# Selective scan on one core: states turned back by accumulating transposes, with seven states turned, two multiplied on GpSimd and seven on VectorE

## The chip, the cores and the metric

The kernel runs on one core of a Trainium2 chip. The metric is the device time of one execution in microseconds, and the figure for a kernel is the median of its runs. Before the change it is 4896.74 us (three runs, 4896.57 to 4897.34). All other times in this document come from one profiled execution and its trace.

## The reference, cut to what matters

The program is two decoder layers on an input of 2 x 2048 x 512 in float32: a state-space mixer, a cross-attention and a quantised feed-forward in the first layer, then a selective scan, another cross-attention and an 8-bit matmul in the second. The change touches only the selective scan:

```python
def step(h, inp):
    u_t, dt_t, B_t, C_t = inp
    dA = jnp.exp(jnp.clip(dt_t[..., None] * A, -20.0, 0.0))
    dB_u = jnp.clip(dt_t[..., None] * B_t[:, None, :] * u_t[..., None], -10.0, 10.0)
    h = jnp.clip(h * dA + dB_u, -100.0, 100.0)
    y = jnp.einsum('bds,bs->bd', h, C_t)
    return (h, y)
```

There are 1024 channels and 16 states per channel. For each state the recurrence over time h = h * dA + dB_u runs by itself, and y is the sum over the 16 states of h times C, where C depends on time but not on the channel.

## The kernel before, in words

The program is a row of hand-written stages, each with one instruction stream per engine and semaphores between them; nothing reorders the streams. `scan_stage` (L2124) takes 4096 time columns (2 sequences of 2048) in 4 chunks of 1024 columns, and in each chunk 8 blocks of 128 channels. One chunk and one block is called a round here; there are 32 rounds, and each goes through the 16 states n = 0 to 15 in order. Within a round a "step" n is what an engine's loop does at that state. In rounds 0 to 7 and 16 to 23 a sequence begins and the scans start from 0; in the other 16 rounds they start from a carried column, `hc`.

For every state GpSimd multiplies B by dt*u (`products`, L2313, tile X, a ring of 4), ScalarE computes the decay exp(dt*A) into PSUM (`decay`, L2335, tile A, two halves), and VectorE scans (L2489). What is done with the scanned h depends on the state's kind:

- VectorE states (8 of them before: 1, 2, 5, 8, 11, 13, 14, 15): the scan overwrites A, VectorE multiplies it by C into Z (L2494), and TensorE adds Z to the sum `yp` in PSUM by a product with the identity (`add`, L2437, two matmuls of 512 columns).
- GpSimd states (`ON_POOL`, L2120: 4, 7, 10): the scan writes H, GpSimd multiplies by C into Z (`outputs`, L2320), and TensorE adds Z in the same way, two steps later.
- Turned states (`ON_PE`, L2121: 0, 3, 6, 9, 12): the scan writes H. TensorE turns H in two halves of four 128 x 128 blocks each into the one PSUM buffer `tp` (`turn` in the tensor stream, L2417), so that time lies on partitions and C is one number per partition. ScalarE copies each half to `hT` scaled by C (`turn` in the scalar stream, L2365). TensorE then turns `hT` back by a matmul against the identity that adds to `yp` (`fold`, L2424, eight blocks).

TensorE's step n does, in this order (L2449 to L2464): turn the first half of state n-1, turn the second half of n-2, fold n-3, add a GpSimd state n-2, one `gate` matmul (another product that shares the stage, L2446, 8 per round, at n = 0 to 3 and 8 to 11), and add state n if it is a VectorE state. ScalarE's step n does: the carried column of n (`carry`, L2347, a copy in the rounds that begin a sequence), the decay of n+2, after state 15 the copy of the finished sum to `yo` and its store (`store`, L2371), at n = 4 and 12 the copy of the gate product (`keep_z`, L2378), and then the half-turn copies of n-1 and n-2. So three single buffers tie TensorE to ScalarE: `tp` holds one half, `hT` one state (a half-turn copy waits, through `mm`, for the fold of the state before), and the store waits for the last add. The decay of n+2 stands in ScalarE's queue behind whatever half-turn copy came before it. H has three slots, given out in turn to the turned and GpSimd states (`slot`, L2206); a scan into a slot waits until the slot's last user has been turned or multiplied. Z has four.

SP loads B and C of a chunk as broadcasts to 128 partitions, 512 KB each (`load_b_c`, L2250); C is loaded only for states that are not turned.

Of the kernel before, what the change touches and what calls it, by code (L numbers as in the profile page):

```python
# [17 lines left out]
P = 128  # L18
# [2098 lines left out]
TC = 1024  # L2117


ON_POOL = (4, 7, 10)  # L2120
ON_PE = (0, 3, 6, 9, 12)  # L2121


def scan_stage(nc, keepA, flag, ident, win_t, dt_d, w_d, xd_d, xt_d, y_d, z_d):  # L2124
# [6 lines left out]
    CU = CB * NS  # L2131
    NP, NE = len(ON_POOL), len(ON_PE)
    ND, NZ = NS - NP - NE, NS - NE
    RX, RZ, RH = 4, 4, 3
    TQ = TC // P
    FIRST = min(n for n in range(NS) if n not in ON_POOL + ON_PE)
    with ExitStack() as ctx:
        s = Scope(nc, ctx, "sc")
        idn = s.sb("idn", [P, P])
# [5 lines left out]
        hT = s.sb("hT", [P, TQ, P])  # L2145
# [7 lines left out]
        yp = s.ps("yp", [P, TC])  # L2153
# [7 lines left out]
        bb = [s.sem(f"bb{n}") for n in range(NS)]  # L2161
        cc = [s.sem(f"cc{n}") for n in range(NS) if n not in ON_PE]
        din = [s.sem(f"din{n}") for n in range(2)]
# [4 lines left out]
        def place(k):  # L2168

            i, c, n = k // CU, k // NS % CB, k % NS  # L2170
            return i, c, n

        def on_pool(n):

            return n in ON_POOL

        def on_pe(n):

            return n in ON_PE

        def on_dve(n):

            return not (on_pool(n) or on_pe(n))

        def pooled(k):

            return k // NS * NP + sum(m < k % NS for m in ON_POOL)

        def turned(k):

            return k // NS * NE + sum(m < k % NS for m in ON_PE)

        def on_own(k):

            return k - pooled(k) - turned(k)

        def zed(k):

            return k - turned(k)

        def last_turned(k):

            same = [m for m in ON_PE if m < k % NS]
            return k // NS * NS + same[-1] if same else (k // NS - 1) * NS + ON_PE[-1]

        def slot(n):  # L2206

            return sorted(ON_POOL + ON_PE).index(n) % RH

        def same_slot(k):  # L2210

            users = [m for m in sorted(ON_POOL + ON_PE) if slot(m) == slot(k % NS)]
            p = users.index(k % NS) - 1
# [186 lines left out]
        @block.tensor  # L2400
        def _(pe):
            pe.wait_ge(cst, 17)

            def rows(i, k):

                pe.wait_ge(crd, 1 + (i + 1) * 16)
                pe.wait_ge(tc, 1 + turned(k) * TQ)
                for b in range(TQ):
                    nc.tensor.transpose(tp[:, b * NS:(b + 1) * NS], cr[:, b * P:(b + 1) * P], idn[0:NS, 0:NS]).then_inc(ctm, 1)

            def turn(k, h):

                pe.wait_ge(sn, 1 + k + 1)
                pe.wait_ge(tc, 1 + turned(k) * TQ + h * (TQ // 2))
                pe.wait_ge(ctk, 1 + min(NCH, 1 + (k + NS) // CU))
                for b in range(TQ // 2):
                    last = nc.tensor.transpose(tp[:, b * P:(b + 1) * P], H[:, slot(k % NS), h * TB + b * P:h * TB + (b + 1) * P], idn[:])  # L2417
                last.then_inc(te, 1)

            def fold(k):  # L2420

                pe.wait_ge(tc, 1 + turned(k) * TQ + TQ)
                for b in range(TQ):
                    last = nc.tensor.matmul(yp[:, b * P:(b + 1) * P], hT[:, b], idn[:], start=False, stop=False)  # L2424
                last.then_inc(mm, 1)

            def add(k):

                _, _, n = place(k)
                if on_pool(n):  # L2430
                    pe.wait_ge(cp, 1 + NP + pooled(k) + 1)
                else:
                    pe.wait_ge(cd, 1 + on_own(k) + 1)
                if n == FIRST:
                    pe.wait_ge(yev, 1 + k // NS)
                for e in range(TC // TB):
                    last = nc.tensor.matmul(yp[:, e * TB:(e + 1) * TB], idn[:], Z[:, zed(n) % RZ, e * TB:(e + 1) * TB], start=(n == FIRST), stop=(n == NS - 1))  # L2437
                last.then_inc(mm, 1)

            def gate(t, q):  # L2440

                pe.wait_ge(xin[q], 1 + (t // CB + 1) * 16)
                pe.wait_ge(wzi[q], 1 + (t + 1) * 16)
                if q == 0:
                    pe.wait_ge(zev, 1 + t)
                nc.tensor.matmul(zp[:], wz[:, q], xz[:, q], start=(q == 0), stop=(q == KD - 1)).then_inc(zm, 1)  # L2446

            rows(0, 0)
            for k in range(NU_):  # L2449
                i, c, n = place(k)  # L2450
                if n == 0 and c == CB - 1 and i + 1 < NCH:
                    rows(i + 1, k)
                if on_pe(n - 1):
                    turn(k - 1, 0)
                if on_pe(n - 2):
                    turn(k - 2, 1)
                if on_pe(n - 3):
                    fold(k - 3)
                if on_pool(n - 2):
                    add(k - 2)  # L2460
                if k % UZ < KD:
                    gate(k // UZ, k % UZ)
                if on_dve(n):
                    add(k)  # L2464
# [980 lines left out]
```

## Time and profile before

| | us |
|---|---|
| median of three runs | 4896.74 |
| profiled execution, span from first to last instruction | 4897.8 |
| scan stage, first scan to end of last product | 2532.75 to 4032.85 |
| a round that begins a sequence (1 to 7, 17 to 23) | 45.90 |
| a round that continues one (9 to 15 and most of 25 to 31) | 46.13 |

The profiled execution is known by its span, 1.1 us above the median of the runs; no other time is recorded for it. The scan stage is where the profile shows VectorE almost always busy, with GpSimd and TensorE not far below. A round's time is the distance between two scans of state 0 in VectorE's timeline. Averages over the span say little here, since the other stages have other limits; the timelines of one round are what counts.

### The profile page before, as it was taken

How to read it: one execution, taken by the hardware profiler on the slowest of the kernel's cores; microseconds unless marked ns; L12 is line 12 of the kernel's file. 1: busy time of each engine (PE TensorE's matmuls, PEld its weight loads, DVE VectorE, ACT ScalarE, POOL GpSimd, SP SyncE). 2: the span in 40 equal slices, each digit the busy share in tenths (PEclk: the TensorE clock that was granted, in tenths of full speed). 3: DMA queues.
4: the chain of work that ended last, by engine and by line, in shares of the span. 5: the costliest groups of instructions: out<-in, count | busy, mean ns of one | idle time of the engine just before them, and what ended most of it. 6: DMA issues, size and time to landing. Idle time of an engine off the chain costs nothing. (4 is left out here: it accounts for less than half of the span.)

```text
span 4897.8 us, 49536 instructions
## 1 busy us (share of the span) xinstructions
PE 4208.9 (86%) x16112; PEld 2393.5 (49%) x16120; DVE 3498.2 (71%) x3891; ACT 2223.7 (45%) x3966; POOL 2663.7 (54%) x1559
## 2 busy tenths in 40 slices
PE   8998987799999369979928888888888887988887
PEld 6776875444444124433315555555555553435554
DVE  5554438522377555559878999999999997955777
ACT  1211115322354721048746766666766664523433
POOL 4545965000033011028878999999999986632221
PEclk9999987699999689989969999999999999999999
DMA  3333235222377855435562151151251217720110
GB/s 108 96 92 80 79 103 169 88 101 105 129 284 278 322 220 206 154 123 184 190 217 75 61 185 61 61 175 66 66 171 66 69 42 256 279 86 9 35 35 35
DMA packets 365651, 631.95 MB, mean 129 GB/s; under 512 B 67431, under 2 KB 152840, under 8 KB 353363
## 3 DMA queue, kind: packets, MB, share of 16 engines
q1 hardware_dynamic: 327234, 585.22, 34.2%
q10 hardware_dynamic: 38160, 43.56, 2.5%
q8 instruction: 132, 2.16, 0.2%
q14 instruction: 125, 1.02, 0.1%
HBM read 400.53 MB, written 228.15 MB: 128 GB/s over the span
## 5 line engine op out<-in xcount | busy, mean ns | idle before, releaser
L2313 POOL TENSOR_TENSOR sc_X<-sc_Bm,sc_w 128x1024 f32<-128x1024 f32 x512 | 1193.3, 2368 | 101.0 <-DVE sc_A L2489 41.6
L2437 PE MATMUL sc_yp<-sc_Z,sc_idn 128*128 128x512 f32 x1408 | 674.9, 602 | 22.7 <-DVE sc_Z L2494 20.8
L1375 PE MATMUL ff_ps<-ffn_R,hand_w 128*128 128x512 f32 x1536 | 662.8, 594 | 0.7 <-ACT ffn_R L1414 0.7
L2335 ACT ACTIVATE sc_A<-sc_dt,keep_A 128x1024 f32<-128x1024 f32 x512 | 575.1, 1123 | 162.8 <-DVE sc_Z L2494 83.3
L1375 PEld LDWEIGHTS ff_ps<-ffn_R,hand_w 128*128 128x128 f32 x1536 | 292.0, 191 | 365.9 <-issue 364.4
L2365 ACT ACTIVATE sc_hT<-sc_tp,sc_ct 128x128 f32<-128x128 f32 x1280 | 362.8, 366 | 174.4 <-PE sc_tp L2417 173.3
L2437 PEld LDWEIGHTS sc_yp<-sc_Z,sc_idn 128*128 128x128 f32 x1408 | 248.5, 191 | 272.8 <-issue 209.6
L2424 PEld LDWEIGHTS sc_yp<-sc_idn,sc_hT 128*128 128x128 f32 x2560 | 306.6, 192 | 113.2 <-ACT sc_hT L2365 80.1
L2424 PE MATMUL sc_yp<-sc_idn,sc_hT 128*128 128x128 f32 x2560 | 317.8, 277 | 15.4 <-ACT sc_hT L2365 15.4
L2494 DVE TENSOR_TENSOR sc_Z<-sc_A,sc_Cm 128x1024 f32<-128x1024 f32 x256 | 313.5, 1224 | 8.8
L2489 DVE TENSOR_TENSOR_SCAN sc_A<-sc_A,sc_X 128x1024 f32<-128x1024 f32 x128 | 292.1, 2282 | 32.1 <-ACT sc_A L2335 27.7
L75 POOL TENSOR_TENSOR gp_pbd<-gp_r,ssm_msk 128x512 f32<-128x512 f32 x144 | 182.0, 1264 | 237.0 <-DVE gp_r L478 237.0
L2489 DVE TENSOR_TENSOR_SCAN sc_A<-sc_A,sc_hc,sc_X 128x1024 f32<-128x1024 f32 x128 | 299.6, 2341 | 2.8 <-ACT sc_A L2335 2.8
L2417 PE MATMUL sc_tp<-sc_idn,sc_H 128*128 128x128 f32 x1280 | 196.1, 276 | 118.6 <-DVE sc_A L2489 69.9
L2489 DVE TENSOR_TENSOR_SCAN sc_H<-sc_A,sc_X 128x1024 f32<-128x1024 f32 x128 | 287.3, 2274 | 11.7 <-POOL sc_X L2313 11.0
L2489 DVE TENSOR_TENSOR_SCAN sc_H<-sc_A,sc_hc,sc_X 128x1024 f32<-128x1024 f32 x128 | 295.1, 2336 | 0.1
L2446 PE MATMUL sc_zp<-sc_xz,sc_wz 128*128 128x512 f32 x512 | 266.0, 601 | 30.1 <-issue 18.2
L2417 PEld LDWEIGHTS sc_tp<-sc_idn,sc_H 128*128 128x128 f32 x1280 | 150.2, 141 | 285.0 <-issue 177.5
L1419 ACT ACTIVATE ff_o<-ff_ps,hand_scx 128x512 f32<-128x512 f32 x192 | 129.2, 683 | 336.4 <-PE ff_ps L1375 305.5
L2922 POOL TENSOR_TENSOR fi_pr<-fi_pr,fi_rp 128x1232 f32<-128x1232 f32 x32 | 72.0, 2249 | 369.5 <-DVE fi_rp L3189 369.5
L1505 DVE TENSOR_REDUCE ff_amg<-ff_o 128x1 f32<-128x512 f32 x96 | 65.7, 686 | 271.0 <-ACT ff_o L1419 270.9
L1767 PE MATMUL in_ps<-in_xt,in_win 128*128 128x512 f32 x512 | 241.3, 630 | 5.4 <-ACT in_xt L1815 5.4
(423 smaller groups left out, 8096.3 us busy)
## 6 DMA issues: line engine op xcount, KB each, us to landing
sc_Bm<-d_xd SPq DMA_DIRECT2D x64, 512.0 KB, 7.6
ffn_gate_d<-ff_o SPq DMA_DIRECT2D x96, 256.0 KB, 2.3
ffn_up_d<-ff_o SPq DMA_DIRECT2D x96, 256.0 KB, 6.2
ffn_g_d<-ff_z SPq DMA_DIRECT2D x24, 1024.0 KB, 6.4
ffn_R<-ffn_up_d SPq DMA_DIRECT2D x22, 1024.0 KB, 13.3
sc_Cm<-d_xd SPq DMA_DIRECT2D x44, 512.0 KB, 8.2
ffn_R<-ffn_g_d SPq DMA_DIRECT2D x19, 1024.0 KB, 10.5
hand_x<-d_x SPq DMA_DIRECT2D x16, 1024.0 KB, 7.2
```

The costliest lines, as they stand in the source:

```text
L75: return eng.tensor_tensor(out.rearrange("p g (c m) -> p g c m", m=16), packed.unsqueeze(2).broadcast_to([P, n, CH, 16]), mask.rearrange(" ...
L1375: last = nc.tensor.matmul(ps[:, 2 + t % 6], w[:, k, h * P:(h + 1) * P], xt[:, n, k], start=(k == 0), stop=(k == KD - 1))
L1767: last = nc.tensor.matmul(ps[:, r % 2], win[:, k, c * P:(c + 1) * P], xt[:, k], start=(k == 0), stop=(k == KD - 1))
L2313: nc.gpsimd.tensor_tensor(X[:, k % RX], Bm[:, n], w[:, j % 2], ALU.mult).then_inc(db, 1)
L2335: nc.scalar.activation(A[:, k % 2], dt[:, j % 2], ACT.Exp, scale=keepA[:, n:n + 1]).then_inc(ex, 1)
L2365: nc.scalar.activation(hT[:, q], tp[:, b * P:(b + 1) * P], ACT.Copy, scale=ct[:, i % 2, q, n:n + 1]).then_inc(tc, 1)
L2417: last = nc.tensor.transpose(tp[:, b * P:(b + 1) * P], H[:, slot(k % NS), h * TB + b * P:h * TB + (b + 1) * P], idn[:])
L2424: last = nc.tensor.matmul(yp[:, b * P:(b + 1) * P], hT[:, b], idn[:], start=False, stop=False)
L2437: last = nc.tensor.matmul(yp[:, e * TB:(e + 1) * TB], idn[:], Z[:, zed(n) % RZ, e * TB:(e + 1) * TB], start=(n == FIRST), stop=(n == NS - 1))
L2446: nc.tensor.matmul(zp[:], wz[:, q], xz[:, q], start=(q == 0), stop=(q == KD - 1)).then_inc(zm, 1)
L2489: nc.vector.tensor_tensor_scan(h, a, X[:, k % RX], 0.0 if first else hc[:, k % CU:k % CU + 1], ALU.mult, ALU.add).then_inc(sn, 1)
L2494: nc.vector.tensor_tensor(Z[:, zed(n) % RZ], a, Cm[:, ci(n)], ALU.mult).then_inc(cd, 1)
```

## The change

Two tables set which states are of which kind, and the fold's matmuls are issued as transposes that add to what stands in PSUM. Turned are now 0, 2, 4, 6, 8, 10, 12; GpSimd multiplies 5 and 11; VectorE multiplies 1, 3, 7, 9, 13, 14, 15. C is loaded for 9 states instead of 11.

```diff
-ON_POOL = (4, 7, 10)
-ON_PE = (0, 3, 6, 9, 12)
+ON_POOL = (5, 11)
+ON_PE = (0, 2, 4, 6, 8, 10, 12)
...
-                    last = nc.tensor.matmul(yp[:, b * P:(b + 1) * P], hT[:, b], idn[:], start=False, stop=False)
+                    last = nc.tensor.matmul(yp[:, b * P:(b + 1) * P], hT[:, b], idn[:], start=False, stop=False, is_transpose=True)
```

On TensorE, the middle of a round before, from the add of state 2 to the add of state 8 (L2417 turns, L2424 folds, L2437 adds, L2446 is the gate product; "x8" under L2417 is two halves in a row):

```order
L2437 MATMUL sc_yp<-sc_Z,sc_idn 128x512 x2
L2424 MATMUL sc_yp<-sc_idn,sc_hT 128x128 x8
L2446 MATMUL sc_zp<-sc_xz,sc_wz 128x512
L2417 MATMUL sc_tp<-sc_idn,sc_H 128x128 x8
L2437 MATMUL sc_yp<-sc_Z,sc_idn 128x512 x2
L2424 MATMUL sc_yp<-sc_idn,sc_hT 128x128 x8
L2437 MATMUL sc_yp<-sc_Z,sc_idn 128x512 x2
L2417 MATMUL sc_tp<-sc_idn,sc_H 128x128 x8
L2446 MATMUL sc_zp<-sc_xz,sc_wz 128x512
L2437 MATMUL sc_yp<-sc_Z,sc_idn 128x512 x2
```

The same stretch now, on the same engine, from the add of state 3 to the add of state 9:

```order
L2437 MATMUL sc_yp<-sc_Z,sc_idn 128x512 x2
L2417 MATMUL sc_tp<-sc_idn,sc_H 128x128 x8
L2424 MATMUL sc_yp<-sc_idn,sc_hT 128x128 x8
L2417 MATMUL sc_tp<-sc_idn,sc_H 128x128 x8
L2424 MATMUL sc_yp<-sc_idn,sc_hT 128x128 x8
L2437 MATMUL sc_yp<-sc_Z,sc_idn 128x512 x4
L2417 MATMUL sc_tp<-sc_idn,sc_H 128x128 x4
L2446 MATMUL sc_zp<-sc_xz,sc_wz 128x512
L2417 MATMUL sc_tp<-sc_idn,sc_H 128x128 x4
L2424 MATMUL sc_yp<-sc_idn,sc_hT 128x128 x8
L2446 MATMUL sc_zp<-sc_xz,sc_wz 128x512
L2437 MATMUL sc_yp<-sc_Z,sc_idn 128x512 x2
```

The adds of states 5 and 7 now stand together behind four half-turns and two folds, and the second half of state 6 stands behind them.

VectorE's order in steps 0 to 8 of a round before (the scan is listed as SCALAR_TENSOR_TENSOR; into sc_H for turned and GpSimd states):

```order
L2489 SCALAR_TENSOR_TENSOR sc_H<-sc_A,sc_X 128x1024
L2489 SCALAR_TENSOR_TENSOR sc_A<-sc_A,sc_X 128x1024
L2494 TENSOR_TENSOR sc_Z<-sc_A,sc_Cm 128x1024
L2489 SCALAR_TENSOR_TENSOR sc_A<-sc_A,sc_X 128x1024
L2494 TENSOR_TENSOR sc_Z<-sc_A,sc_Cm 128x1024
L2489 SCALAR_TENSOR_TENSOR sc_H<-sc_A,sc_X 128x1024 x2
L2489 SCALAR_TENSOR_TENSOR sc_A<-sc_A,sc_X 128x1024
L2494 TENSOR_TENSOR sc_Z<-sc_A,sc_Cm 128x1024
L2489 SCALAR_TENSOR_TENSOR sc_H<-sc_A,sc_X 128x1024 x2
L2489 SCALAR_TENSOR_TENSOR sc_A<-sc_A,sc_X 128x1024
L2494 TENSOR_TENSOR sc_Z<-sc_A,sc_Cm 128x1024
```

And now, on VectorE in the same steps:

```order
L2489 SCALAR_TENSOR_TENSOR sc_H<-sc_A,sc_X 128x1024
L2489 SCALAR_TENSOR_TENSOR sc_A<-sc_A,sc_X 128x1024
L2494 TENSOR_TENSOR sc_Z<-sc_A,sc_Cm 128x1024
L2489 SCALAR_TENSOR_TENSOR sc_H<-sc_A,sc_X 128x1024
L2489 SCALAR_TENSOR_TENSOR sc_A<-sc_A,sc_X 128x1024
L2494 TENSOR_TENSOR sc_Z<-sc_A,sc_Cm 128x1024
L2489 SCALAR_TENSOR_TENSOR sc_H<-sc_A,sc_X 128x1024 x3
L2489 SCALAR_TENSOR_TENSOR sc_A<-sc_A,sc_X 128x1024
L2494 TENSOR_TENSOR sc_Z<-sc_A,sc_Cm 128x1024
L2489 SCALAR_TENSOR_TENSOR sc_H<-sc_A,sc_X 128x1024
```

One product fewer stands in a round, and there are now two places, states 4 to 6 and 10 to 12, where three scans into H follow each other without a product between.

## Rows read from the trace of the kernel before

**Rows 1.** Waits of the scan stage: engine, line, releaser, us in total, times, longest.
```profile
DVE sc_A L2489 <- ACT sc_A L2335: 30.5, 20, 17.6
```

**Rows 2.** VectorE's timeline, a round that begins a sequence: start, us, [idle before].
```profile
2601.37 2.28 DVE L2489 TENSOR_TENSOR_SCAN sc_H<-sc_A,sc_X 128x1024 f32<-128x1024 f32 x1
2603.57 2.27 DVE L2489 TENSOR_TENSOR_SCAN sc_A<-sc_A,sc_X 128x1024 f32<-128x1024 f32 x1
...
2607.02 2.29 DVE L2489 TENSOR_TENSOR_SCAN sc_A<-sc_A,sc_X 128x1024 f32<-128x1024 f32 x1
...
2636.87 2.30 DVE L2489 TENSOR_TENSOR_SCAN sc_A<-sc_A,sc_X 128x1024 f32<-128x1024 f32 x1 [0.64 <-ACT sc_A L2335]
```

**Rows 3.** VectorE's timeline, a round that continues a sequence.
```profile
3015.30 2.34 DVE L2489 TENSOR_TENSOR_SCAN sc_H<-sc_A,sc_hc,sc_X 128x1024 f32<-128x1024 f32 x1
3017.56 2.33 DVE L2489 TENSOR_TENSOR_SCAN sc_A<-sc_A,sc_hc,sc_X 128x1024 f32<-128x1024 f32 x1
...
3021.07 2.35 DVE L2489 TENSOR_TENSOR_SCAN sc_A<-sc_A,sc_hc,sc_X 128x1024 f32<-128x1024 f32 x1
```

**Rows 4.** Whole rounds: us, busy PE, PEld, DVE, ACT, POOL, granted clock, DMA.
```profile
2774.56:2820.46 45.90, 40.88 (x181) 23.84 (x180) 44.99 (x24) 32.10 (x76) 44.10 (x20) 1.00 0.18 58
3015.30:3061.44 46.14, 40.95 (x182) 23.83 (x182) 45.86 (x26) 30.53 (x59) 44.05 (x20) 1.00 0.17 58
```

**Rows 5.** TensorE's timeline, steps 8 to 10 of round 4.
```profile
2767.13 1.95 PE L2424 MATMUL sc_yp<-sc_idn,sc_hT 128*128 128x128 f32 x16
2768.91 1.88 PE L2437 MATMUL sc_yp<-sc_Z,sc_idn 128*128 128x512 f32 x4
2770.63 1.02 PE L2446 MATMUL sc_zp<-sc_xz,sc_wz 128*128 128x512 f32 x2
2771.49 0.60 PE L2417 MATMUL sc_tp<-sc_idn,sc_H 128*128 128x128 f32 x4
2771.93 1.02 PE L2446 MATMUL sc_zp<-sc_xz,sc_wz 128*128 128x512 f32 x2
```

**Rows 6.** ScalarE's timeline, steps 10 and 11 of round 4, and a store.
```profile
2772.13 1.14 ACT L2365 ACTIVATE sc_hT<-sc_tp,sc_ct 128x128 f32<-128x128 f32 x4 [2.60 <-PE sc_tp L2417]
...
2773.41 1.12 ACT L2335 ACTIVATE sc_A<-sc_dt,keep_A 128x1024 f32<-128x1024 f32 x1
2774.47 1.12 ACT L2365 ACTIVATE sc_hT<-sc_tp,sc_ct 128x128 f32<-128x128 f32 x4
...
2787.93 1.01 ACT L2371 COPY sc_yo<-sc_yp 128x1024 f32<-128x1024 f32 x1 [1.48 <-PE sc_yp L2437]
...
2789.34 0.19 ACT L2347 COPY sc_hc<-sc_H 128x1 f32<-128x1 f32 x1 [0.40 <-ACT sc_yo L2371]
```

**Rows 7.** TensorE's timeline in round 26, where the granted clock fell.
```profile
3768.35 0.60 PE L2417 MATMUL sc_tp<-sc_idn,sc_H 128*128 128x128 f32 x4
3770.64 0.63 PE L2417 MATMUL sc_tp<-sc_idn,sc_H 128*128 128x128 f32 x4 [1.69 <-DVE sc_A L2489]
3771.40 3.68 PE L2437 MATMUL sc_yp<-sc_Z,sc_idn 128*128 128x512 f32 x4
```

**Rows 8.** A stretch with a lower granted clock, columns as in Rows 4.
```profile
3771.48:3774.89 3.41, 3.41 (x4) 1.38 (x5) 3.41 (x2) 3.19 (x6) 3.41 (x2) 0.50 0.00 0
```

**Rows 9.** VectorE later in round 26.
```profile
3790.52 2.36 DVE L2489 TENSOR_TENSOR_SCAN sc_A<-sc_A,sc_hc,sc_X 128x1024 f32<-128x1024 f32 x1 [0.91 <-ACT sc_A L2335]
```

**Rows 10.** A stretch of the last stage with transposes alone: TensorE's timeline.
```profile
4648.65 1.47 PE L2977 MATMUL fi_big<-keep_fi_idn,fi_pr 128*77 128x128 f32 x12
```

**Rows 11.** The same stretch, columns as in Rows 4.
```profile
4648.80:4652.10 3.30, 1.33 (x13) 1.09 (x11) 3.27 (x8) 1.41 (x2) 1.85 (x2) 1.00 0.00 0
```

**Rows 12.** The first round: a load of C, TensorE's and VectorE's long wait.
```profile
2557.45 1.05 SPq L2254 DMA_DIRECT2D sc_Cm<-d_xd  x1
2578.17 2.05 PE L2446 MATMUL sc_zp<-sc_xz,sc_wz 128*128 128x512 f32 x2 [18.15 <-issue]
2590.97 2.30 DVE L2489 TENSOR_TENSOR_SCAN sc_A<-sc_A,sc_X 128x1024 f32<-128x1024 f32 x1 [17.57 <-ACT sc_A L2335]
```

## The prediction

> **What bounds the kernel now.** I read three views: the waits of the scan stage, to see who makes VectorE wait; VectorE's timeline over whole rounds, for the pace; and the timelines of TensorE and ScalarE around the one wait that recurs. VectorE has 30.5 us of waits in the whole stage, all for ScalarE's decay; 17.6 are one wait in the first round [rows 1]. The rest of the time it works back to back, so its pace sets the stage: a scan into H holds it 2.20 us, a scan with its product 3.45 in a round that begins a sequence [rows 2], 2.26 and 3.51 in one that continues [rows 3]. Eight of each give 45.2 and 46.1; the measured rounds are 45.90 and 46.14 [rows 4], and the difference of 0.64 in the first kind is the wait before scan 13 [rows 2]. Such waits come in 14 rounds, 9.0 of the 12.9 us that lie outside the first round's long one; the other 4 are in four uneven rounds.
>
> The reader is to see what stands behind that wait: TensorE is in a queue of fold, add, gate (1.78, 1.72 and 0.86 from start to start) before it comes to the half-turn of state 9 at 2771.49 [rows 5]; ScalarE has been idle 2.60 us for it; its four copies then precede the decay that VectorE waits for [rows 6]. So just under VectorE's bound lies a ring: half-turn, half-turn copy, fold, next copy, decay.
>
> **What the change takes off VectorE.** One product per round becomes a plain scan into H: 3.45 - 2.20 = 1.25 us. Nine of 2.20 and seven of 3.455 give 43.9; nine of 2.25 and seven of 3.52 give 44.9. If nothing else were late, rounds would be 2.0 and 1.25 shorter.
>
> **GpSimd.** It loses one of 19 products a round, 44.1 x 18/19 = 41.8 us busy [rows 4], still under the new bound; state 5's and 11's outputs have over 2 us to spare before TensorE asks for them. Cost nothing.
>
> **TensorE.** Two adds go (2 x 1.72). A fold is now eight transposes. The trace has no transpose that adds; the half-turn beside it (four blocks of the same size in 0.44 [rows 5]) is the nearest row and gives 0.87 a fold, the old fold gives 1.78 as upper end. I take 0.87. Two more states are turned, each 0.87 for turning and 0.87 for folding. Work in a round was 11 x 1.72 + 5 x (1.78 + 0.87) + 8 x 0.86 = 39 us and becomes 9 x 1.72 + 7 x 1.74 + 8 x 0.86 = 34.5. What counts is where it stands.
>
> **The ring in the new order.** I step through one beginning round from its scan 0 (time 0), with decays at 1.06, half-turn copies at 1.0 (1.14 to their end), the carried copy 0.1 to 0.25, and 0.2 from a half-turn's last issue to its use [rows 5, 6].
> - To scan 9 (23.5) all decays are in time. State 4's second half is copied by 21.4; then TensorE turns state 6 (0.43), folds 4 (0.86), adds 5 and 7 (3.44), and turns the second half of 6 only at 26.2. ScalarE copies it from 26.85 to 27.99, and decay 11 ends at 29.2, where scan 11 was due at 29.15.
> - The first half of 8 waits for the fold of 6, copied by 30.7; decay 12 ends at 31.8. The gate and add of 9 hold TensorE to 31.9, so 8's second half is turned at 32.5. Scan 12 needs that H slot and starts at 32.6; due was 31.3. Decay 13 comes behind that half's copy, ends at 34.8: scan 13 is 1.30 late.
> - At the end: 10's copy ends at 39.1, then TensorE has the first half of 12, fold 10, adds 11 and 13, the second half of 12, add 14, fold 12 and add 15 in line, to 48.7. The store copy starts at 48.9; store and next carried copy are 1.41 apart [rows 6]; decay 2 of the next round ends at 51.5, where scan 2 was due at 50.8: 0.68 late.
>
> So the round is 43.9 + 1.30 + 0.68 = 45.88, against 45.90: the gain on VectorE is given back to the ring. The same steps in a continuing round (no carried copies, longer scans) leave scan 13 late by 0.5 and scan 2 by 0.25: 44.9 + 0.75 = 45.65, against 46.14. Without anything more: 15 x 0.02 + 16 x 0.48 = 8 us gained, and 4 in the uneven rounds.
>
> **First round.** TensorE's 18.15 us wait is for a gate's weights, which SP issues behind all loads of B and C [rows 12]. Two loads of C fewer, over 1.05 us each in that queue, bring them some 3 us forward: 3 gained (0 to 8).
>
> **The clock.** In the trace the granted clock is 1.00 in ordinary rounds [rows 4]. Twice, in rounds 26 and 27, it fell to 0.50 (1.2 GHz) for 3.41 us, the first of them here [rows 8]. What TensorE had done before: two half-turns in 3.05 us, with 1.69 idle [rows 7]. An add then took 3.68 instead of 1.88, 1.8 lost [rows 7, 5], and VectorE waited 0.91 later in the round [rows 9]. Every continuing round of before has such a thin stretch between 3 and 5, and 2 of 16 fell.
> The new order has two thinner ones in every round. From the add of 3 (14.3) to that of 5 (22.75) TensorE has 3.4 us of work in 8.5, and only one half-turn between 17.9 and 21.5. From the gate at 35.9 to the fold of 10 at 39.6 it has 0.86 in 3.7. So I expect the clock to fall far more often: at each place in a bit under every second round, 0.85 falls a round (an estimate; ends 2/32 as before and 2). After the first place come adds 5 and 7, after the second the line that ends in the store. Both stand on the ring, which has no slack left, so of 1.7 us lost I pass 1.55 on to VectorE. 31 x 0.85 x 1.55 = 41 us.
>
> The Trainium skill ("TensorE: Matmul & The Clock Gate", Part 4: PE-mode transpose) says that transposes do not count as work for that gate. By it both places would fall in every round, 31 x 2 x 1.55 = 96. The trace speaks against it: twelve transposes alone, after which TensorE idles, had the clock at 1.00 [rows 10, 11].
>
> **The sum.** -8 - 4 - 3 + 41 = +26 us on the profiled execution's span of 4897.8; the median lies 1.1 under it, so 4896.7 + 26 = 4923.
>
> **Rivals.**
> 1. The clock holds. For it: every thin stretch but two of before kept it at 1.00. Against: those were half as long. Then 4896.7 - 15 = 4882.
> 2. The ring has slack that I miss and VectorE alone bounds: 15 x 2.0 + 16 x 1.25 + 4 + 3 = 57, so 4840. For it: VectorE is the engine at 45 of 45.9 us [rows 4]. Against: the ring already showed through in 14 rounds with five turned states.
> 3. The clock falls at both places in every round: 4896.7 - 15 + 96 = 4978. It is decided by whether the transposes there keep the clock up; the change ceases to gain at 15 / 48 = 0.31 falls a round.
> 4. The fold is not shortened by being a transpose (1.78). Folds 4, 6, 10 and 12 stand on the ring: 4 x 0.91 x 31 = 113, so about 4995 with the clock kept up by the longer folds. Nothing in the trace excludes it.
>
> **How the numbers follow.** Forecast 0.58, its own range 4901 to 4944 (0.4 to 1.3 falls a round, 48 us for one in every round). Rival 1: 0.20; rival 2: 0.07; rival 3: 0.11; rival 4: 0.04. The range of 8 in 10, 4875 to 4955, takes in rival 1 and the lower part of the way to rival 3; it leaves out rivals 2, 4 and the rest of 3. About 0.2% (10 us) is what a measurement can tell from no change. Slower by more: 0.49 of the forecast, 3 and 4, 0.64. Faster: rival 2 and most of rival 1, with a little of the forecast, 0.24. Within: 0.12.
>
> **What will show it.** Right: L2424 transposes eight per state with half the old time per fold; rounds around 45.5 to 47.5 and uneven, no longer one number; VectorE waiting before scans 11 to 13 and scan 2, for ScalarE; granted clock below 0.97 over the stage, in stretches that begin near scans 8 and 13. Wrong: even rounds of 43.9 and 44.9 (rival 2), even rounds of 45.6 to 45.9 with clock 1.00 (rival 1), rounds over 48.5 (rivals 3, 4), or a wait for GpSimd, which I put at nothing.

## The result and the profile after

| | us |
|---|---|
| before, median of four runs | 4897.04 (4896.57 to 4900.83) |
| changed kernel, median of four runs | 4950.82 (4947.99 to 4952.80) |
| ratio to before, 95% interval | 1.0105 [1.0092, 1.0118] |
| profiled execution of the changed kernel, span | 4946.2 |

The change costs 54 us: slower as forecast and inside the range of 8 in 10 (4875 to 4955), but twice the forecast's 26 and above the forecast's own range (4901 to 4944). The profiled spans differ by 48.4 (the profiled execution was the fastest of the four), and that splits cleanly. Rounds 1 to 31 of the scan stage, up to the start of VectorE's last product, run from 2592.27 to 4075.8, 1483.5 us against 1430.2 before: +53.3. The first round ends 9.1 us earlier than before (2592.27 against 2601.37), and what follows the scan stage takes 4.2 more.

First the whole stage, a round that begins a sequence, one that continues one, and a stretch of 3.4 us; columns as in [rows 4].

```profile
2592.00:4076.00 1484.00, 1182.98 (x5109) 687.51 (x5108) 1378.19 (x714) 1088.77 (x2568) 1290.69 (x555) 0.96 0.25 86
2640.23:2688.18 47.95, 37.97 (x166) 22.42 (x164) 44.05 (x24) 36.00 (x91) 41.89 (x19) 0.96 0.17 57
3120.71:3168.39 47.68, 38.23 (x165) 22.07 (x164) 44.92 (x24) 34.36 (x76) 41.94 (x19) 0.96 0.17 56
2682.43:2685.84 3.41, 3.41 (x14) 2.75 (x13) 3.38 (x3) 1.93 (x6) 3.41 (x2) 0.50 0.45 114
```

Rounds take 47.95 and 47.68 where [rows 4] show 45.90 and 46.14. VectorE's own work is down to 44.05 and 44.92, so 3.9 and 2.8 us of each round are waits. The granted clock is 0.96 over the stage, where before the stage's row read:

```profile
2601.00:4033.00 1432.00, 1270.73 (x5613) 744.26 (x5612) 1409.64 (x745) 968.79 (x2072) 1358.63 (x586) 1.00 0.27 91
```

The last of the four rows above is one fall to 0.50 (1.2 GHz). There are 32 of them in rounds 1 to 31, each 3.41 us long, and 27 of the 31 distances between them are 47.78 or 47.79 us: about one a round.

VectorE's waits in the scan stage (columns as in [rows 1], where one wait for ScalarE made up most of 30.5 us):

```profile
DVE sc_H L2489 <- ACT sc_A L2335: 45.0, 50, 2.1
DVE sc_H L2489 <- PE sc_tp L2417: 41.8, 21, 16.2
DVE sc_H L2489 <- POOL sc_X L2313: 20.6, 13, 10.9
DVE sc_A L2489 <- ACT sc_A L2335: 18.8, 20, 1.2
```

The longest waits, 10.9 and 16.2, belong to the first round; the rest recurs. The 0.8 that the profile puts on GpSimd before scan 12 in continuing rounds are not GpSimd's: in round 10 the product for that scan ends 4.97 us before the scan starts, and the half-turn that frees its H slot is issued 0.79 before it. VectorE's timeline of round 2, with all its waits (columns as in [rows 2]):

```profile
2640.23 2.28 DVE L2489 TENSOR_TENSOR_SCAN sc_H<-sc_A,sc_X 128x1024 f32<-128x1024 f32 x1
2643.73 2.30 DVE L2489 TENSOR_TENSOR_SCAN sc_A<-sc_A,sc_X 128x1024 f32<-128x1024 f32 x1 [1.23 <-ACT sc_A L2335]
...
2648.27 2.29 DVE L2489 TENSOR_TENSOR_SCAN sc_H<-sc_A,sc_X 128x1024 f32<-128x1024 f32 x1 [0.98 <-ACT sc_A L2335]
...
2672.07 2.29 DVE L2489 TENSOR_TENSOR_SCAN sc_H<-sc_A,sc_X 128x1024 f32<-128x1024 f32 x1 [0.21 <-ACT sc_A L2335]
...
2675.60 2.29 DVE L2489 TENSOR_TENSOR_SCAN sc_H<-sc_A,sc_X 128x1024 f32<-128x1024 f32 x1 [1.24 <-PE sc_tp L2417]
```

Four scans are late: 1, 2, 11 and 12, in the places forecast (11 to 13 and 2), and scan 1 on top. TensorE's timeline of the same round shows why (columns as in [rows 5]; the last two rows are from round 12, a continuing one):

```profile
2664.69 1.04 PE L2424 MATMUL sc_yp<-sc_idn,sc_hT 128*128 128x128 f32 x8
2665.56 3.60 PE L2437 MATMUL sc_yp<-sc_Z,sc_idn 128*128 128x512 f32 x8
2678.01 1.02 PE L2446 MATMUL sc_zp<-sc_xz,sc_wz 128*128 128x512 f32 x2
2679.50 0.63 PE L2417 MATMUL sc_tp<-sc_idn,sc_H 128*128 128x128 f32 x4 [0.47 <-issue]
2682.16 0.85 PE L2417 MATMUL sc_tp<-sc_idn,sc_H 128*128 128x128 f32 x4 [2.03 <-issue]
2682.80 1.92 PE L2424 MATMUL sc_yp<-sc_idn,sc_hT 128*128 128x128 f32 x8
2684.50 4.27 PE L2437 MATMUL sc_yp<-sc_Z,sc_idn 128*128 128x512 f32 x8
```
```profile
3143.00 1.68 PE L2424 MATMUL sc_yp<-sc_idn,sc_hT 128*128 128x128 f32 x8
3144.47 4.68 PE L2437 MATMUL sc_yp<-sc_Z,sc_idn 128*128 128x512 f32 x8
```

Between the end of the gate at 2679.03 and the next half-turn at 2682.16 TensorE does one half-turn and idles 0.47 and 2.03 us around it. The clock falls at 2682.43, just before the line fold 10, adds 11 and 13 begins. Its two adds take 4.27 where the two in the second row, at the full clock, took 3.60. The line ends in the store, and ScalarE's copies of the next round come behind the store:

```profile
2693.56 1.01 ACT L2371 COPY sc_yo<-sc_yp 128x1024 f32<-128x1024 f32 x1 [1.91 <-PE sc_yp L2437]
2694.97 0.19 ACT L2347 COPY sc_hc<-sc_H 128x1 f32<-128x1 f32 x1 [0.40 <-ACT sc_yo L2371]
```

In round 12 the fall comes at the other place of the forecast, before adds 5 and 7, which then take 4.68. Nearly every round has its fall at one place or the other, in long runs: before adds 5 and 7 in rounds 4 to 7 and 11 to 18, before the store in 1 to 3, 7 to 9 and 18 to 31. Only rounds 7 and 18, where the place changes, have both, and round 10 has none. The first place lies 22.4 to 24.8 us after scan 0, near scan 8 as forecast; the second lies 41.8 to 43.3 us after it, behind scan 14 and later than the forecast's scan 13. Round 4 (49.62), which pays for its own fall and for the one before round 3's store, is the only one that pays for two.

### The profile page after: what moved, and what is told of

Its sections match the earlier page's. It is cut to its first block and busy times, and to the rows that moved or that the text cites. A ratio compares the mean times of both kernels' runs of the same rounds, so it can differ in the third digit from the quotient of the medians.

```text
span 4946.2 us, 49158 instructions
## 1 busy us (share of the span) xinstructions
PE 4117.2 (83%) x15600; PEld 2335.1 (47%) x15608; DVE 3466.0 (70%) x3859; ACT 2347.1 (47%) x4478; POOL 2592.6 (52%) x1527
## 5 line engine op out<-in xcount | busy, mean ns | idle before, releaser
L2365 ACT ACTIVATE sc_hT<-sc_tp,sc_ct 128x128 f32<-128x128 f32 x1792 | 512.0, 372 | 282.0 <-PE sc_tp L2417 156.7
L2437 PE MATMUL sc_yp<-sc_Z,sc_idn 128*128 128x512 f32 x1152 | 569.8, 629 | 2.7 <-DVE sc_Z L2494 2.7
L2417 PE MATMUL sc_tp<-sc_idn,sc_H 128*128 128x128 f32 x1792 | 279.3, 279 | 308.5 <-issue 184.9
L2417 PEld LDWEIGHTS sc_tp<-sc_idn,sc_H 128*128 128x128 f32 x1792 | 201.9, 141 | 549.1 <-issue 354.2
L2489 DVE TENSOR_TENSOR_SCAN sc_H<-sc_A,sc_X 128x1024 f32<-128x1024 f32 x144 | 325.7, 2279 | 74.0 <-PE sc_tp L2417 34.7
L2489 DVE TENSOR_TENSOR_SCAN sc_H<-sc_A,sc_hc,sc_X 128x1024 f32<-128x1024 f32 x144 | 333.2, 2339 | 33.6 <-ACT sc_A L2335 17.5
L2437 PEld LDWEIGHTS sc_yp<-sc_Z,sc_idn 128*128 128x128 f32 x1152 | 225.4, 206 | 244.1 <-issue 225.1
L2494 DVE TENSOR_TENSOR sc_Z<-sc_A,sc_Cm 128x1024 f32<-128x1024 f32 x224 | 274.3, 1224 | 7.7
L2446 PE MATMUL sc_zp<-sc_xz,sc_wz 128*128 128x512 f32 x512 | 265.5, 601 | 15.2 <-issue 14.3
L2489 DVE TENSOR_TENSOR_SCAN sc_A<-sc_A,sc_hc,sc_X 128x1024 f32<-128x1024 f32 x112 | 262.1, 2340 | 7.7 <-ACT sc_A L2335 7.7
L2424 PE MATMUL sc_yp<-sc_idn,sc_hT 128*128 128x128 f32 x1792 | 253.2, 288 | 0.0
L484 DVE STREAM_TRANSPOSE gp_tbd<-gp_pbd 128x512 f32<-128x512 f32 x160 | 113.3, 709 | 178.4 <-POOL gp_pbd L75 178.3
```

The source lines that it names most:

```text
L2365: nc.scalar.activation(hT[:, q], tp[:, b * P:(b + 1) * P], ACT.Copy, scale=ct[:, i % 2, q, n:n + 1]).then_inc(tc, 1)
L2489: nc.vector.tensor_tensor_scan(h, a, X[:, k % RX], 0.0 if first else hc[:, k % CU:k % CU + 1], ALU.mult, ALU.add).then_inc(sn, 1)
L2494: nc.vector.tensor_tensor(Z[:, zed(n) % RZ], a, Cm[:, ci(n)], ALU.mult).then_inc(cd, 1)
```

## The experiments

Two theories stand against each other for the 54 us. **Clock:** falls at the two thin places (the stretches of a round in which TensorE has little to do) cost about 1.7 a round, and without them the changed kernel is where the one before is. **Ring:** seven turned states make the ring half-turn, copy, fold, copy, decay too long by itself, and the falls are incidental. All runs are compared with runs of the kernel before on the same chip (medians 4900.6 to 4902.8 there).

| kernel | median (range) | ratio to before | rounds, beginning / continuing |
|---|---|---|---|
| old states, fold as transpose | 4885.62 (4881.41 to 4888.46) | 0.9969 [0.9957, 0.9982] | 45.16 / 46.13 |
| new states, fold as product | 5117.78 (5109.92 to 5122.84) | 1.0444 [1.0426, 1.0461] | 52.2 / 51.9 and more |
| changed, kept busy in the thin places | 4895.14 (4891.22 to 4899.30) | 0.9987 [0.9978, 0.9997] | 46.24 / 46.00 |
| changed, gates moved there | 4852.05 (4846.65 to 4857.71) | 0.9895 [0.9878, 0.9911] | 44.47 / 44.85 and more |
| gates moved, kept busy | 4842.41 (4840.33 to 4847.89) | 0.9883 [0.9866, 0.9899] | 44.47 / 44.85 |
| the same with four H slots | 4841.70 (4840.89 to 4844.84) | 0.9881 [0.9864, 0.9897] | the same |
| changed, kept busy elsewhere | 5063.05 (5061.83 to 5064.61) | 1.0332 [1.0315, 1.0349] | 51.2 / 51.1 and more |
| changed, kept busy by transposes | 4895.01 (4891.12 to 4897.06) | 0.9985 [0.9975, 0.9995] | 46.24 / 46.00 |

### The two parts of the change alone

Only the fold changed, in the states of before:

```diff
-last = nc.tensor.matmul(yp[...], hT[:, b], idn[:], start=False, stop=False)
+last = nc.tensor.matmul(yp[...], hT[:, b], idn[:], start=False, stop=False, is_transpose=True)
```

> The old tables of states (five turned, three on GpSimd, eight on VectorE), only the fold issued as transposes that add. Theory (the ring and the clock): the fold takes half the time, the recurring 0.64 us wait before scan 13 in the rounds that begin a sequence goes (15 x 0.64 = 10 us), but the thin stretch between states 3 and 5 becomes emptier, so the clock falls in more rounds, each for about 0.9 us: 4895 us (4880 to 4912). Rival A (transposes that add are what is slow): L2424 per fold not under 1.5 us and the time over 4910.

Measured 4885.62, 15 us faster. The time fits; the price put on a fall does not. Two rounds of this kernel, columns as in [rows 4]: the first without a fall, the second with one.

```profile
2641.74:2686.91 45.17, 37.30 (x143) 18.93 (x140) 44.89 (x26) 32.26 (x75) 44.07 (x20) 1.00 0.18 59
2777.22:2822.38 45.16, 38.12 (x143) 19.91 (x140) 44.88 (x26) 32.15 (x75) 44.06 (x20) 0.96 0.18 60
```

Both take the same time, VectorE's bound of 45.2. Inside the second round the fall lies here:

```profile
2793.83:2797.24 3.41, 3.41 (x8) 1.83 (x8) 3.41 (x3) 2.88 (x8) 3.41 (x2) 0.50 0.09 31
```
```profile
2793.69 0.97 PE L2417 MATMUL sc_tp<-sc_idn,sc_H 128*128 128x128 f32 x4 [2.37 <-DVE sc_A L2489]
2794.45 3.27 PE L2437 MATMUL sc_yp<-sc_Z,sc_idn 128*128 128x512 f32 x4
```

There are 18 falls in rounds 1 to 31, and all rounds but 8, 16 and 24, the first of a chunk, are 45.16 or 46.13 long whether they have one or not: the shorter folds left TensorE slack, and a fall eats slack first. The 0.64 wait before scan 13 [rows 2] is gone in every round.

The other part alone, the new tables with the fold left as a product:

```diff
-ON_POOL = (4, 7, 10)
-ON_PE = (0, 3, 6, 9, 12)
+ON_POOL = (5, 11)
+ON_PE = (0, 2, 4, 6, 8, 10, 12)
```

> The new tables of states, the fold as a matmul as before (1.78 us). Theory: folds 4, 6, 10 and 12 stand on the ring, 4 x 0.91 us a round more than the changed kernel without its falls of the clock, and fewer falls since TensorE has more to do in the thin stretches: about 5010 us (4985 to 5050), and the granted clock higher than in the changed kernel. Rival A (transposes that add are slow or cost the clock by themselves): at or under 4950.

A miss: 5117.78, above the range. The falls are fewer, as expected: 15 in rounds 1 to 31. A continuing round without one:

```profile
3075.86:3127.77 51.91, 42.67 (x221) 27.60 (x220) 45.10 (x24) 34.16 (x75) 41.97 (x19) 1.00 0.16 52
```

Set against the 46.00 of the round without falls below, the fold as a product costs 5.9 a round. Four folds on the ring make 4 x 0.91 = 3.6, seven make 6.4: by this sum nearly every fold lies on the ring, not four; which of them do was not followed in the trace. So in this order of states it is the transposing that makes seven turned states bearable, and the ring, not VectorE, sets the pace.

### Taking the falls away

The changed kernel, with matmuls that nobody reads put into the thin places:

```diff
+def keep_busy(t):
+    pe.wait_ge(zev, 1 + t + 1)
+    for b in range(TB // P):
+        nc.tensor.matmul(zp[:, b*P:(b+1)*P], idn[:], idn[:], start=True, stop=True)
...
+if n in (4, 5, 6, 12):
+    keep_busy(k // UZ)
```

> The changed kernel, and in steps 4, 5, 6 and 12 of each round TensorE does four more products of the identity with itself (128 columns each, about 0.9 us) into the gate's PSUM tile while that is free; their output is read by nobody. TensorE gets 3.5 us more work a round, placed where it idles. Theory (the clock): granted clock 1.00 over the scan stage, rounds of 46.2 and 46.0 us instead of 47.95 and 47.69, 4898 us (4888 to 4912). Rival B (the ring by itself is that slow, the falls of the clock cost nothing): 4950 or more. Rival C (transposes don't keep the clock up, so a little more work doesn't either): falls remain, 4940 or more.

Measured 4895.14. TensorE is busy 2.5 us longer in a round and the kernel is 55 us faster than the changed one. The stage, and a round of each kind:

```profile
2592.50:4024.00 1431.50, 1258.37 (x6099) 772.51 (x6098) 1375.33 (x713) 1089.32 (x2567) 1289.40 (x555) 1.00 0.27 89
2638.90:2685.15 46.25, 40.48 (x197) 24.85 (x196) 43.95 (x25) 36.04 (x93) 41.84 (x19) 1.00 0.17 58
3008.91:3054.90 45.99, 40.50 (x197) 24.86 (x196) 44.81 (x24) 34.33 (x76) 41.84 (x19) 1.00 0.17 58
```

One fall is left in 31 rounds (round 23, 47.93 us), the clock reads 1.00, and the rounds are nearly even. The extra products do not lengthen the ring by themselves: wherever no fall had come before, VectorE's waits in the changed kernel are the same to 0.02 us (0.21 and 1.24 before scans 11 and 12 of round 2, 0.63 before scan 2 of round 5, against 0.19, 1.24 and 0.63 in round 2 here). Where round 2 of the changed kernel had the line at half the clock, the same line is now (L2452 are the extra products):

```profile
2678.04 1.16 PE L2452 MATMUL sc_zp<-sc_idn 128*128 128x128 f32 x8 [0.94 <-ACT sc_zo L2378]
2679.12 0.63 PE L2417 MATMUL sc_tp<-sc_idn,sc_H 128*128 128x128 f32 x4
2679.59 1.04 PE L2424 MATMUL sc_yp<-sc_idn,sc_hT 128*128 128x128 f32 x8
2680.46 3.60 PE L2437 MATMUL sc_yp<-sc_Z,sc_idn 128*128 128x512 f32 x8
```

The fold is back from 1.92 to 1.04 and its adds from 4.27 to 3.60. The control puts as many products elsewhere:

```diff
-if n in (4, 5, 6, 12):
+if n in (7, 13, 14, 15):
```

> Control to the run in which TensorE was kept busy: the changed kernel with the same four extra groups of products a round, but in steps 7, 13, 14 and 15, where TensorE has a queue, and not in the thin stretches at 4 to 6 and 12. Theory: the falls remain, about one a round, and the extra work of some 0.9 us a group stands on the ring, so rounds grow by 1.5 to 3.5 us: 5000 to 5060 us. Rival (any extra work keeps the clock up, or the gain of that run had another cause): under 4950 with the clock at 1.00.

Measured 5063.05, 3 us above what was expected. Its rounds 2 and 5:

```profile
2642.24:2693.49 51.25, 41.29 (x197) 26.08 (x196) 44.05 (x24) 35.97 (x91) 41.91 (x19) 0.97 0.15 52
2795.91:2847.11 51.20, 41.24 (x197) 26.08 (x196) 44.05 (x24) 35.97 (x91) 41.90 (x19) 0.97 0.15 52
```

The falls stay (35 in rounds 1 to 31), so it is the place of the extra work and not its amount that holds the clock. How the 3.3 us by which these rounds are longer than the changed kernel's divide over the products that now stand in front of the store was not taken apart.

Does work that only transposes hold the clock as well? The Trainium skill ("TensorE: Matmul & The Clock Gate", Part 4: PE-mode transpose) says that transposes do not count as work for the clock gate in the way that products do; by that the clock would fall at both places, as in rival 3. The same places, filled with transposes:

```diff
-for b in range(TB // P):
-    nc.tensor.matmul(zp[:, b*P:(b+1)*P], idn[:], idn[:], start=True, stop=True)
+for b in range(2 * TB // P):
+    nc.tensor.transpose(zp[:, b % 4 * P:(b % 4 + 1) * P], idn[:], idn[:])
```

> The changed kernel with the extra work of the kept-busy run in the same places (steps 4, 5, 6 and 12), but as eight transposes of the identity a step (about 0.87 us) instead of four products, into the same free tile, read by nobody. TensorE then does nothing but transposes in the two thin stretches. Theory (a float32 transpose keeps the clock up as a product does): clock at 1.00, rounds of 46.2 and 46.0 us, 4895 us (4888 to 4905). Rival C (transposes don't count for the clock, as the Trainium skill's page says): about one fall a round or more stays, 4940 us or more.

Measured 4895.01, the same as with products, and the same clock:

```profile
2592.50:4024.00 1431.50, 1257.69 (x6102) 761.78 (x6101) 1376.10 (x713) 1089.67 (x2568) 1290.89 (x555) 1.00 0.27 89
```

In round 2 of this run TensorE does nothing but transposes from 2655.02 to 2663.53, 8.5 us, and the adds behind them take 3.60. Here the Trainium skill and the measurement differ, and the measurement decides: the clock reads 1.00, so in these places float32 transposes keep the clock up.

### Taking the ring's load away

The gates hang on nothing that the scan does and can stand elsewhere. They go from steps 0 to 3 and 8 to 11 into the thin places, the copies and loads that belong to them follow (TensorE's part of the edit):

```diff
-if k % UZ < KD:
-    gate(k // UZ, k % UZ)
+GATES = {4: (0, (0, 1)), 5: (0, (2,)), 6: (0, (3,)), 10: (1, (0,)), 11: (1, (1,)), 12: (1, (2, 3))}
+if n in GATES:
+    for q in GATES[n][1]:
+        gate(2 * (k // NS) + GATES[n][0], q)
```

> The changed kernel with the gate products (L2446) taken out of steps 0 to 3 and 8 to 11 and put at steps 4, 4, 5, 6 and 10, 11, 12, 12, their copy by ScalarE at steps 7 and 14 instead of 4 and 12. Same work in all. Theory: the clock holds, and TensorE comes to the half-turns of 6 and 8 up to 1.7 us earlier, so rounds of 44.5 to 45.0 and 45.0 to 45.4 us: 4850 us (4840 to 4870). Rival B (the ring alone, falls cost nothing): the falls go but the time stays over 4890. Rival D (a gate in steps 4 to 6 delays the half-turns of 4): no better than 4898.

Measured 4852.05: the size came as expected, but the clock did not hold, so that is in part luck. A beginning and a continuing round without cost, and a continuing one that a fall of three times the usual length made 2.2 longer:

```profile
2767.20:2811.67 44.47, 36.38 (x165) 20.84 (x164) 43.84 (x24) 36.15 (x92) 41.86 (x19) 1.00 0.18 60
3084.64:3129.49 44.85, 37.68 (x167) 21.91 (x166) 44.61 (x25) 34.77 (x75) 41.82 (x19) 0.96 0.19 59
2992.78:3039.79 47.01, 39.72 (x165) 23.45 (x164) 44.89 (x25) 34.60 (x75) 42.27 (x19) 0.89 0.18 56
```

A shorter ring and a clock that holds are two gains, not one. The ring's lateness is nearly gone (44.47 and 44.85 against VectorE's 43.9 and 44.9; beginning rounds still wait 0.2 before scans 2 and 12), but the falls moved along, 25 of them, nearly all to the steps that the gates left (5 to 7 us after scan 0). There is more slack behind them, so most cost nothing; eleven rounds are 0.7 to 2.2 longer than in the next kernel, 16 us in all. The trace is of the slowest of the four runs (4857.71). The expectation below counts twelve rounds and 17 us, which takes in some length that the next kernel has too. Products in those steps,

```diff
+if n in (0, 1, 2):
+    keep_busy(2 * (k // NS) - 1)
```

> The kernel with the gates moved, and in steps 0, 1 and 2 of each round, which the gates have left empty, four products of the identity with itself into the gate's free PSUM tile, read by nobody. In the run with the gates moved the clock still fell in 25 rounds, 5 to 7 us after scan 0; most cost under 0.3 us, but twelve rounds were 0.3 to 2.2 us longer, 17 us in all. Theory (the clock): the falls go, all rounds 44.2 to 44.5 and 44.85 us, 4835 us (4826 to 4848). Rival (those rounds are long for another reason): 4850 or more.

take all but one away: 4842.41, 1.2% under the kernel before. It was expected at 4835 and landed inside its range; between the medians the falls gave 10 us.

```profile
2989.37:3034.22 44.85, 39.16 (x191) 23.76 (x189) 44.60 (x25) 34.74 (x75) 41.85 (x19) 1.00 0.20 59
```

VectorE's 44.60 busy us stand in 44.85: the continuing rounds are back at VectorE's bound, the beginning ones (44.47) 0.5 above it.

Last, the wait that the changed kernel shows before scan 12, for a half-turn that frees an H slot (41.8 us in the waits above). Is the slot itself the limit?

```diff
-RX, RZ, RH = 4, 4, 3
+RX, RZ, RH = 4, 4, 4
```

> The same with four H slots instead of three, so that scan 12 no longer waits until state 8 is turned. Theory: scan 13's decay is due no earlier, so what scan 12 gains scan 13 waits: within 5 us of the run beside it. Rival (the slot is what the ring hangs on): 8 us faster or more (31 rounds by 0.27), with rounds of 43.9 to 44.1 us at a sequence's begin.

4841.70 against 4842.41: no difference, but in that order of gates the slot was no limit to begin with. Without the fourth slot VectorE's waits in rounds 1 to 31 are 6.8 us for ScalarE's decays and 0.5 for GpSimd, and none for a half-turn. So the run does not answer the question for the changed kernel, where the wait is 1.24 us long and the slot was not tried. There scan 13's decay ends 0.13 us before scan 13 starts in round 3 and 0.26 in round 10; as an estimate from these, a fourth slot alone would give no more than that a round.

## Why the prediction was right in direction and short in size

- **Before: two readings too short.** The 30.5 us are VectorE's waits for ScalarE, not all its waits: 15.2 more are for GpSimd, nearly all in the first round. Besides the 14 regular ones, the short waits for ScalarE lie in five uneven rounds, not four (8, 16, 24, 26 and 27). Neither changes the sum.
- **Fold: right.** Eight transposes that add took 0.87 from the first one's start to the add behind them (2664.69 to 2665.56 in round 2), as taken from the half-turn. The end at 1.78 (rival 4) is out for the size, though its price was put too low: 5.9 a round, not 3.6.
- **VectorE's share: right.** 44.05 and 44.92 busy against 43.9 and 44.9. **GpSimd: right.** 41.89 against 41.8, and no recurring wait that is its own (the 0.8 before scan 12 is a half-turn's, as shown above).
- **Ring: right in place, too small.** Without falls the rounds are 46.24 and 46.00 where 45.88 and 45.65 were worked out. In the even rounds of the kept-busy kernel scans 11 and 12 are late by 0.27 and 1.32 in a beginning round (1.30 was expected for the two together), scan 2 by 0.71 (0.68 expected); in a continuing one scan 12 is late by 0.88 and scan 2 by 0.23 (0.5 and 0.25). Each of these is the idle time and some 0.08 that a scan loses by not starting behind another. The shortfall lies on the way to scan 12, as its half-turn and the scan (L2497 there) show in that kernel, in a round that starts at 2638.90 and of whose waits 0.71 come before:

```profile
2671.76 0.60 PE L2417 MATMUL sc_tp<-sc_idn,sc_H 128*128 128x128 f32 x4
```
```profile
2672.57 2.29 DVE L2497 TENSOR_TENSOR_SCAN sc_H<-sc_A,sc_X 128x1024 f32<-128x1024 f32 x1 [1.23 <-PE sc_tp L2417]
```

  The half-turn's issue stands at 32.15 when the 0.71 are taken off, where 31.9 was stepped to, and 0.81 pass from there to the scan where 0.7 had been taken. The step "so the round is 45.88: the gain on VectorE is given back to the ring" is what failed first: the -8 - 4 of the sum was about -0.5 (1431.4 us in rounds 1 to 31 of the kept-busy kernel, of which its one fall is 1.7, against 1430.2 before). That is 11.5 of the 24.3 us which these rounds lie above the forecast's +29.
- **Falls: right in kind, too few.** 0.85 a round at 1.55 made 41. Measured: 32 falls that a scan of these rounds feels (the one before round 0's store counts, the last one, 4 us before the stage's end, does not), against one in the kept-busy kernel. 1483.5 - 1431.4 = 52.1 us lie between the two, 1.68 for each of the 31 by which they differ. All 32 make 53.8, and that is the other 12.8. Half the clock for 3.41 us takes an estimated 1.7 from a TensorE that is never idle in it, and VectorE gets nearly all of it; 0.13 too much was kept back.
- **"At each place in a bit under every second round": near by accident of the mean, wrong in the picture.** The profiled execution has one fall a round, in long runs at the same place, so the rounds are nearly even (47.95 and 47.69) and not uneven as forecast.
- **First round: too small.** The gates' matmuls started at 2571.60 instead of 2578.17; 3.4 of that is that the stage's first scan itself came earlier (2529.36 against 2532.75), and 3.2 are left for the shorter queue of loads, about what the prediction had counted. The round ended 9.1 earlier instead of 3. The other runs show how loose this split is: with the new tables, and nothing changed ahead of the stage, its first scan came at 2527.65 to 2532.37, and the gates' matmuls 42.25 to 44.51 after it with nine loads of C, against 44.95 and 45.42 in the two kernels with eleven. So the earlier first scan is within what differs from run to run, and the loads are worth 0.4 to 3.2.
- **Later stages** took 4.2 more; nothing had been counted there, and its cause stays open. So +26 becomes 26 + 11.5 + 12.8 - 6.1 + 4.2 = 48.4.
- **Rivals.** Rival 1 (the clock holds, 4882) was the right description of what the falls hide, as the kept-busy kernel shows, with 4895 as its true size. Rival 2 (VectorE's bound, 4840) needs the gates moved. Then the time is 4842, though beginning rounds take 44.47 and not 43.9; the first round made up for that, 57.7 long against 68.6 before, where the rival had 3 us, so it is in part luck that the number comes out. Rival 3 (both places in every round) is out twice: two rounds of 31 had both, and transposes hold the clock.

Of the two theories, then: the 54 us are the clock's, since holding it gives all of them back (55.7 between the medians, 58 by the ratios to before, as the chips differ); and the ring is why the change then gains next to nothing (0.13%: the interval just leaves out 1, and it is less than the 0.2% that the prediction set as no change) instead of the 57 us that VectorE's shorter work offered. Transposing alone, without the new states, gains 15.

## What to carry to other kernels

Before work is taken off an engine that runs in bursts, look for the stretches that become nearly empty and at what stands behind each: a fall of the clock was free here where slack follows, and cost its full 1.7 us where the next work is on the ring that sets the pace (18 falls in the kernel that only transposes its folds, 32 in the changed one). Movable work (here a second product's matmuls) belongs into the empty stretches, away from the ring: it serves both ends, and where none is left, matmuls that nobody reads do. When a ring paces a kernel, every handoff in it is to be read from the trace to a few hundredths: a third of a microsecond too little per round was 11 us here.

## What the runs showed of the hardware

- A transpose that adds to PSUM takes no longer than one that does not: 8 blocks of 128 x 128 in float32 in 0.87 us, against 1.78 as products with the identity [rows 5].
- The falls come about once a round, but do not quite keep step with it: in rounds of 47.69 and of 47.95 us alike they came 47.79 apart, so that their place drifts (42.37, 42.20, 42.04 us after scan 0 in rounds 1 to 3; 41.82 to 42.37 in rounds 25 to 31). In the rounds of 51.1 to 51.3 of the kernel kept busy elsewhere they were mostly 51.20 apart. In rounds 1 to 31 of the changed kernel each lasted 3.41; with the gates moved some lasted 6.83 and 10.24.
- Float32 transposes alone held the clock at 1.00 where a stretch with less work had it fall to 0.50: 4895.01 us with transposes as the extra work, 4895.14 with products.
- More work on TensorE can make a kernel faster: 16 extra products a round in the right places gave 55 us; 16 in other places, with the falls left, cost 112, both against the changed kernel.
